# Expert layers reordered: low halves on GpSimd, first layer by token groups with attention's preparation inside it

## The chip, the cores and the metric

One core of a Trainium2 chip runs the whole program. The metric is device time in microseconds: the kernel before took 497.86 us (median of three runs, 497.74 to 500.94). The engines are TensorE (PE in the profile; its weight loads are PEld), VectorE (DVE), ScalarE (ACT), GpSimd (POOL) and SyncE (SP), which issues most transfers. Each works through its own list of instructions in order; they meet only at semaphores.

## The reference

x is (2048 tokens, 128). Three layers follow each other, each on a layer norm of x: an expert layer, an attention layer, and the same expert layer with the same weights again.

```
x = x + 0.5 * ffn(layernorm(x))
x = x + attn(layernorm(x))
x = x + 0.5 * ffn(layernorm(x))

ffn(x):  shared = (silu(x @ sg.T) * (x @ su.T)) @ sd.T
         top 2 of 8 sigmoid(x @ router.T + bias), normalised -> w[t, e]
         combined = sum over e of w[t, e] * ((silu(x @ gate[e]) * (x @ up[e])) @ down[e])
         return shared + combined
```

Inner width is 256. All eight experts are computed for all tokens and weighted (most weights are zero), so with the shared expert there are nine dense experts per layer. The attention layer works in 16 chunks of 128 tokens; it needs, before its first chunk, three products of all tokens: a low-rank projection ("low"), the values and the output gates.

## The kernel before, in words

**Precision by halves.** Every fp32 operand of an expert product is split in two fp16 parts, a high one (a rounded copy) and a low one (the rest), and a product is three fp16 matmuls: high by high, high by low, low by high. So weights, normalised tokens (`xt_hi`, `xt_lo`) and hidden activations (`h_hi`, `h_lo`) each take a pass for the high and a pass for the low part.

**Units.** Tokens come in four groups of 512. A step s is one expert on one group; it has two units (u = 2s + ih), one for each half of the inner width. For a unit, PE does six matmuls of 128x512 into two PSUM banks, gate and up (`unit`, L1231). ACT turns gate into `gate_s` by Silu (L325). DVE multiplies up by `gate_s` into `h32` (`hidden`, L851). ACT writes `h_hi` as a copy of `h32` (L330). The rest `h32 - h_hi` goes to `h_lo` (`rest_of`): on DVE (L857) for most steps, on GpSimd (L559) for the shared expert's. PE then multiplies `h_hi`, `h_lo` by the down weights, in two halves of 12 matmuls of 128x128 (`down_half`, L1210), and DVE adds each half, weighted by the routing weight, to x (`add_half`, L840). All of gate_s, `h32` and the PSUM banks have two buffers: `hidden` of unit u waits until the rest of unit u-2 is written, `unit` u until `hidden` of u-2 is done.

**Order in each queue.** The order is written out by hand for each engine. ACT does, for one unit after the other, Silu, then the copy to `h_hi` (`half`, L318): the Silu of the next unit stands behind the copy of this one. DVE does `add_half`, `hidden`, `rest_of` of the unit before. On PE the down halves follow their unit one to one and a half steps later.

**First layer.** Expert after expert, each over the four groups. Ahead of it come the layer norm of all four groups, their transposes (`turn`, L1176), split (`high`, L302; `low_part`, L770) and the router's products; the top-2 search runs on DVE beside the shared expert's steps. Experts 1 and 2 are split into halves by ACT and DVE, experts 3 to 8 by GpSimd (L583 to L592), which then splits attention's weights and sets its constants (L610 to L651). SP loads an expert as soon as one of three buffers is free.

**Preparation for attention.** After the last expert: layer norm, transposes and, for each group, low projection, values and gates (`prepare`, L1288, L359, L915). GpSimd multiplies the gates by a norm weight (L707).

**Second layer.** It starts while attention's last chunks are finished; then a loop over experts 1 to 8.

Of the kernel before, what the change touches and what calls it, by code (L numbers as in the profile page):

```python
# [15 lines left out]
ALU = mybir.AluOpType  # L16
# [33 lines left out]
BY_ACT = 2  # L50
BY_DVE = (1, 1, 2)
SPF = NG * E

# [35 lines left out]
def macaron_kernel(nc, x_in, consts, w_ffn, w_router, router_bias, w_qkvg, w_low, w_slots, w_out, gnorm, out):  # L89
# [3 lines left out]
    with ExitStack() as ctx:  # L93
# [10 lines left out]
        wsc = sb("wsc", [P, EW])  # L104
# [89 lines left out]
        xt_ps = [bank[6:8] * 2, bank[6:8] * 2, [bank[6]] * 3 + [bank[7]]]  # L194
        router_ps = [bank[5][:, 0:NC * ER], bank[6][:, 0:NC * ER]]

        low_ps, v_ps, g_ps = [b[0:6 * LOW, :] for b in bank[0:2]], bank[2:4], bank[4:6]
# [19 lines left out]
        consts_loaded = sem("consts_loaded")  # L217
# [29 lines left out]
        def _(sp):  # L247
            sp.dma_start(x[:, 0:GT, :], x_d[0]).then_inc(x_loaded[0], 16)
            sp.dma_start(cst[:, :], consts).then_inc(consts_loaded, 16)
            sp.dma_start(wr[:, :], w_router).then_inc(router_loaded, 16)  # L250
            sp.dma_start(rbias[:, :], router_bias).then_inc(router_loaded, 16)
            for g in range(1, NG):
                sp.dma_start(x[:, g * GT:(g + 1) * GT, :], x_d[g]).then_inc(x_loaded[g], 16)
            for e in range(1, E):
                if e == WF:
                    sp.wait_ge(wlo0_done, 1)
                elif e > WF:
                    if e - WF <= BY_ACT:
                        sp.wait_ge(elo_done, e - WF)
                    else:  # L260
                        sp.wait_ge(wscaled, e - WF - BY_ACT)
                sp.dma_start(wf[:, e % WF, :], w_ffn[e]).then_inc(experts_loaded[e], 16)
# [14 lines left out]
        def _(act):  # L277
            act.dma_start(wf[:, 0, :], w_ffn[0]).then_inc(experts_loaded[0], 16)

            def split_first():  # L280

                act.wait_ge(router_loaded, 32)
                act.activation(wr_hi[:, :], wr[:, :], ACT.Copy, scale=WS).then_inc(wr_hi_done, 1)
                act.wait_ge(experts_loaded[0], 16)
                act.activation(w_hi[:, 0, :], wf[:, 0, :], ACT.Copy, scale=WS).then_inc(whi0_done, 1)
# [16 lines left out]
            def high(k, g):  # L302

                act.wait_ge(xt_turned, NG * k + g + 1)
                if k == 1:
                    act.wait_ge(up_done, IH * (NG * (E - 1) + g + 1))
# [6 lines left out]
            def step(f, e, g, first):  # L313

                for ih in range(IH):
                    half(f, e, g, first, ih)

            def half(f, e, g, first, ih):  # L318

                    s = SPF * f + NG * e + g  # L320
                    u = IH * s + ih
                    if not (f == 0 and first and g == 0):
                        act.wait_ge(hmul_done, u - 1)
                    act.wait_ge(gate_done, u + 1)
                    act.activation(gate_s[:, ih, :], gate_ps[ih][:, :], ACT.Silu,  # L325
                                   scale=1.0 / (XS * WS)).then_inc(silu_done, 1)
                    act.wait_ge(hmul_done, u + 1)
                    if not (f == 0 and first):
                        act.wait_ge(down_done, 2 * (s - NG) + 2)
                    act.activation(h_hi[:, g, ih, :], h32[:, ih, :], ACT.Copy).then_inc(hhi_done, 1)  # L330
# [6 lines left out]
            def ffn(f):  # L337
                if f == 0:
                    for g in range(NG):
                        step(f, 0, g, True)  # L340
                        if g == 1:
                            split_expert(1)
                if f:
                    with act.Fori(1, E) as e:
                        for g in range(NG):
                            step(f, e, g, False)
                else:
                    for e in range(1, BY_ACT + 1):
                        for g in range(NG):
                            step(f, e, g, False)  # L350
                            if g == 1 and e < BY_ACT:
                                split_expert(e + 1)
                    with act.Fori(BY_ACT + 1, E - 1) as e:
                        for g in range(NG):
                            step(f, e, g, False)
                    for g in range(NG):
                        step(f, E - 1, g, False)

            def prepare(g):  # L359
# [4 lines left out]
                act.activation(low_st[0:6 * LOW, g * GW:(g + 1) * GW], low_ps[g % 2], ACT.Copy,  # L364
                               scale=1.0 / (XS * WS)).then_inc(S["low_hi_done"], 1)
                act.wait_ge(S["v_projected"], g + 1)
                act.activation(v_all[:, g * GT:(g + 1) * GT, :], v_ps[g % 2][:, :].rearrange("p (c d) -> p c d", d=D), ACT.Copy,
                               scale=1.0 / (XS * WS)).then_inc(S["v_copied"], 1)
                act.wait_ge(S["g_projected"], g + 1)
# [89 lines left out]
            def attn_step(i, n):  # L459
# [21 lines left out]
                if front:  # L481
                    copy_q(*front)

            act.preload_act_table(ACT.Sigmoid)
            apply(0, 0)
            split_first()
            apply(0, 1)
# [1114 lines left out]
```

## Time and profile before

| | |
|---|---|
| runs (3) | 497.86 us median, 497.74 to 500.94 |
| profiled execution | span 498.6 us (this is the time known of it) |
| PE busy | 453.1 us, 91% |
| DVE busy | 419.2 us, 84% |
| ACT busy | 298.6 us, 60% |
| POOL busy | 158.1 us, 32% |
| mean granted TensorE clock | 0.979 of full speed |

A share of busy time is a mean over stages. Cut by stages, the span is: start until the first unit of the first layer (0 to about 20 us), the first layer (to about 175), preparation (to about 191), attention (to about 340, its end mixed with the next stage), the second layer (to about 491) and the last store. PE's busy time counts a matmul until its modelled end, so overlapping matmuls make it look fuller; the distance between starts is what a stage's pace is read from.

### The profile page before, as it was taken

Reading aid. Unit: us, or ns where it says so; the run is one execution under the profiler, and the core shown is the slowest. Engines: PE = TensorE matmul, PEld = TensorE weight load, DVE = VectorE, ACT = ScalarE, POOL = GpSimd, SP = SyncE. Lnnn points to the kernel's source line nnn. Section 1 sums busy time; section 2 is a strip of 40 time slices with the busy share of each in tenths; the row PEclk is TensorE's granted clock in tenths of the full one; section 3 lists DMA queues with packets and bytes.
Section 4 is the critical chain, followed back from the end, with each engine's and each line's share of the span. In section 5 each row is a group of like instructions: output and inputs, shape, how many; then the busy total and the mean of one; then the engine's idle time right before and its main releaser. Section 6 shows DMA issues by size and latency. Waiting matters only on the chain. (4 is left out here: it accounts for less than half of the span.)

```text
span 498.6 us, 12246 instructions
## 1 busy us (share of the span) xinstructions
PE 453.1 (91%) x3935; PEld 317.5 (64%) x3935; DVE 419.2 (84%) x1151; ACT 298.6 (60%) x627; POOL 158.1 (32%) x205
## 2 busy tenths in 40 slices
PE   0799899999999798999999999986988999999996
PEld 0455555666666576779888888863645666666664
DVE  3678999999999964799999999964589999999996
ACT  3655555555556476687878777644745555555553
POOL 2258599800000244345546464534320000000000
PEclk9999999999999989999999999966999999999999
DMA  6000410000000000000000000000000000000002
GB/s 217 32 7 27 140 38 2 0 0 0 0 0 1 1 1 1 1 1 2 0 0 0 0 0 0 1 1 1 1 3 1 1 0 0 0 0 0 0 0 84
DMA packets 6703, 7.06 MB, mean 14 GB/s; under 512 B 818, under 2 KB 5170, under 8 KB 6676
## 3 DMA queue, kind: packets, MB, share of 16 engines
q1 hardware_dynamic: 6532, 6.33, 4.0%
q10 hardware_dynamic: 144, 0.39, 0.2%
q8 instruction: 14, 0.23, 0.2%
q14 instruction: 13, 0.11, 0.1%
HBM read 5.67 MB, written 1.05 MB: 13 GB/s over the span
## 5 line engine op out<-in xcount | busy, mean ns | idle before, releaser
L330 ACT ACTIVATE h_hi<-h 128x512 f16<-128x512 f32 x144 | 90.7, 630 | 132.7 <-DVE h L851 132.7
L851 DVE SCALAR_TENSOR_TENSOR h<-bank,gate_s 128x512 f32<-128x512 f32 x144 | 99.4, 690 | 32.1 <-ACT gate_s L325 27.5
L1226 PE MATMUL bank<-w_hi,h_hi 128*128 (+1 forms) x576 | 105.1, 219 | 13.3 <-DVE h_lo L857 6.7
L1240 PE MATMUL bank<-xt_hi,w_hi 128*128 128x512 f16 x288 | 111.8, 388 | 5.2 <-DVE xt_lo L773 4.2
L1241 PE MATMUL bank<-xt_hi,w_lo 128*128 128x512 f16 x288 | 111.7, 388 | 0.0
L1242 PE MATMUL bank<-xt_lo,w_hi 128*128 128x512 f16 x288 | 111.7, 388 | 0.0
L1226 PE MATMUL bank<-w_hi,h_lo 128*128 (+1 forms) x576 | 104.4, 219 | 0.0
L1226 PE MATMUL bank<-w_lo,h_hi 128*128 (+1 forms) x576 | 104.3, 219 | 0.0
L857 DVE TENSOR_TENSOR h_lo<-h,h_hi 128x512 f16<-128x512 f32 x128 | 92.5, 723 | 0.1
L840 DVE SCALAR_TENSOR_TENSOR x<-bank,wts,x 128x128 f32<-128x128 f32 x288 | 86.4, 342 | 2.0 <-POOL wts L573 1.4
L325 ACT ACTIVATE gate_s<-bank 128x512 f32<-128x512 f32 x144 | 83.6, 581 | 0.0
L1226 PEld LDWEIGHTS bank<-w_hi,h_hi 128*128 128x128 f16 x576 | 56.1, 97 | 38.9 <-DVE h_lo L857 11.3
L1226 PEld LDWEIGHTS bank<-w_lo,h_hi 128*128 128x128 f16 x576 | 56.3, 98 | 11.9
L1226 PEld LDWEIGHTS bank<-w_hi,h_lo 128*128 128x128 f16 x576 | 56.3, 98 | 0.0
L1242 PEld LDWEIGHTS bank<-xt_lo,w_hi 128*128 (+1 forms) x288 | 28.7, 100 | 35.6 <-issue 2.9
L1240 PEld LDWEIGHTS bank<-xt_hi,w_hi 128*128 (+1 forms) x288 | 28.8, 100 | 24.4 <-issue 7.7
L1241 PEld LDWEIGHTS bank<-xt_hi,w_lo 128*128 (+1 forms) x288 | 28.7, 100 | 18.8 <-issue 2.2
L545 POOL TENSOR_SCALAR var_e<-mv 128x4 f32<-128x4 f32 x12 | 3.4, 287 | 90.5 <-issue 68.2
L671 POOL TENSOR_TENSOR state<-state_raw,blocks 128x384 f32<-128x384 f32 x15 | 15.5, 1031 | 45.4 <-PE bank L1431 45.4
L559 POOL TENSOR_TENSOR h_lo<-h,h_hi 128x512 f16<-128x512 f32 x16 | 18.6, 1164 | 28.5 <-ACT h_hi L330 28.5
L394 ACT ACTIVATE qk_t<-bank 96x1024 f16<-96x1024 f16 x16 | 16.3, 1021 | 12.4 <-PE bank L1340 12.4
L298 ACT ACTIVATE xn<-x,shift,rstd 128x128 f32<-128x128 f32 x32 | 13.6, 483 | 13.1 <-DVE shift L760 12.9
(166 smaller groups left out, 828.7 us busy)
## 6 DMA issues: line engine op xcount, KB each, us to landing
wf<-in_w_ffn SPq DMA_DIRECT2D x8, 384.0 KB, 3.4
x<-in_x SPq DMA_DIRECT2D x4, 256.0 KB, 4.7
out_dram<-x SPq DMA_DIRECT2D x4, 256.0 KB, 2.3
cst<-in_consts SPq DMA_DIRECT2D x1, 455.0 KB, 5.0
wf<-in_w_ffn ACTq DMA_DIRECT2D x1, 384.0 KB, 3.9
wqkvg<-in_w_qkvg SPq DMA_DIRECT2D x1, 256.0 KB
wslots<-in_w_slots SPq DMA_DIRECT2D x3, 64.0 KB
wo<-in_w_out SPq DMA_DIRECT2D x1, 64.0 KB
```

What stands on the lines that cost most here:

```text
L325: act.activation(gate_s[:, ih, :], gate_ps[ih][:, :], ACT.Silu, scale=1.0 / (XS * WS)).then_inc(silu_done, 1)
L330: act.activation(h_hi[:, g, ih, :], h32[:, ih, :], ACT.Copy).then_inc(hhi_done, 1)
L394: act.activation(qk_t[0:STACK, p, :, :], qk_t_ps[0:STACK, :].rearrange("p (a t) -> p a t", a=2 * H), ACT.Copy).then_inc(S["qk_t_copied"], 1)
L559: nc.gpsimd.tensor_tensor(h_lo[:, g, ih, :], h32[:, ih, :], h_hi[:, g, ih, :], ALU.subtract).then_inc(hlo_done, 1)
L671: nc.gpsimd.tensor_tensor(state[:, p, :], state_raw[:, :], blocks[:, :], ALU.mult).then_inc(S["state_copied"], 1)
L840: i = nc.vector.scalar_tensor_tensor(x[:, t, :], down_ps[j][:, c % 2 * P:(c % 2 + 1) * P], wts[:, t, e:e + 1] if isinstance(e, int) else w ...
L851: nc.vector.scalar_tensor_tensor(h32[:, ih, :], up_ps[ih][:, :], HS / (XS * WS), gate_s[:, ih, :], ALU.mult, ALU.mult).then_inc(hmul_done, 1)
L857: nc.vector.tensor_tensor(h_lo[:, g, ih, :], h32[:, ih, :], h_hi[:, g, ih, :], ALU.subtract).then_inc(hlo_done, 1)
L1226: i = mm(dst, hp[:, g, ih, c * P:(c + 1) * P], wcols(wp, e, at, D), start=(k == 0), stop=(k == 3 * IH - 1))
L1240: mm(ps[:, :], wcols(w_hi, e, at, P), xt_hi[:, ts], start=True, stop=False)
L1241: mm(ps[:, :], wcols(w_lo, e, at, P), xt_hi[:, ts], start=False, stop=False)
L1242: mm(ps[:, :], wcols(w_hi, e, at, P), xt_lo[:, ts], start=False, stop=True).then_inc(done, 1)
```

## The change

Low halves: every `rest_of` is taken from DVE and put on GpSimd, in both layers. In both layers the down halves of step s-2 now follow the units of step s one to one.

Shared expert: the first layer no longer waits for all four groups. The shared expert's units start when group 0 is ready, and groups 1 to 3 are normalised, transposed and split between its units. The router's products and the search come later (steps 3 to 5). ACT's table for Silu is loaded first; the sigmoid of the router stands at step 3. PE gets filler matmuls ahead of the first transposes.

Order of the first layer: the list `FIRST` gives, for each of 36 steps, expert and group: the shared expert over all groups, then each of experts 1 to 8 on groups 0 and 1, then all eight on group 2, then all eight on group 3. So a group is complete early, and its layer norm and its preparation for attention are put between later steps (`PREP` = 21, 23, 30 for groups 0, 1, 2). Only group 3 is prepared after the layer.

Weights: all eight experts are split by ACT (high, at even steps 2 to 16) and DVE (low, at odd steps 3 to 17). GpSimd splits attention's weights between its rests at steps 7 to 13 and sets attention's constants at step 15. SP loads the identity ahead of the other constants, and attention's weights ahead of experts 4 to 8. PE's, ACT's, DVE's and GpSimd's lists of the first layer are written out without loops.

```diff
+FIRST = ([(0, g) for g in range(NG)] + [(e, g) for e in range(1, E) for g in (0, 1)]
+         + [(e, 2) for e in range(1, E)] + [(e, 3) for e in range(1, E)])
+LAST = [max(s for s in range(SPF) if FIRST[s][1] == g) for g in range(NG)]
+PREP = [LAST[0] + 3, LAST[1] + 4, LAST[2] + 3]
...
+            for e in range(WF + 1, E):
+                sp.wait_ge(elo_done, e - WF)
+                sp.dma_start(wf[:, e % WF, :], w_ffn[e]).then_inc(experts_loaded[e], 16)
```

On ScalarE:

```diff
+            def half(s, slot, ih):
+
+                gate_half(s, ih)
+                high_half(s, slot, ih)
...
+            def first_ffn():
+
+                split_shared()
+                apply(0, 0)
+                high(0, 0)
+                apply(0, 1)
+                gate_half(0, 0)
+                apply(0, 2)
+                high(0, 1)
+                high_half(0, 0, 0)
+                gate_half(0, 1)
+                split_router()
+                high_half(0, 0, 1)
+                high(0, 2)
+                gate_half(1, 0)
+                apply(0, 3)
+                high_half(1, 1, 0)
+                gate_half(1, 1)
+                high(0, 3)
+                high_half(1, 1, 1)
+                for s in range(2, SPF):
+                    half(s, s % NG, 0)
+                    if s % 2 == 0 and 2 <= s <= 2 * (E - 1):
+                        split_expert(s // 2)
+                    if s == 3:
+                        scores(0)
+                    for g in range(NG - 1):
+                        if s == PREP[g] + 1:
+                            apply(1, g)
+                        elif s == PREP[g] + 2:
+                            high(1, g)
+                        elif s == PREP[g] + 3:
+                            low_copy(g)
+                        elif s == PREP[g] + 4:
+                            value_copy(g)
+                    half(s, s % NG, 1)
+                    for g in range(NG - 1):
+                        if s == PREP[g] + 4:
+                            gate_silu(g)
```

On GpSimd:

```diff
+            def first_ffn():
...
+                for s in range(1, SPF):
+                    rest_of(s, s % NG, 0)
...
+                    elif s == 12:
+                        slots_part()
+                    elif s == 13:
+                        slots_low()
+                    elif s == 15:
+                        constants_of_attention(s)
+                    rest_of(s, s % NG, 1)
...
+                    for g in range(NG - 1):
+                        if s == PREP[g]:
+                            tokens(1, g, g + 1)
+                        elif s == PREP[g] + 5:
+                            gates_of(g)
```

On VectorE:

```diff
-            def rest_of(u, g, ih):
-
-                dve.wait_ge(hhi_done, u + 1)
-                nc.vector.tensor_tensor(h_lo[:, g, ih, :], h32[:, ih, :], h_hi[:, g, ih, :],
-                                        ALU.subtract).then_inc(hlo_done, 1)
...
+            def first_ffn():
+
+                moments(0, 0)
+                moments(0, 1)
+                centre(0, 0)
+                split_shared()
+                centre(0, 1)
+                moments(0, 2)
+                low_part(0, 0)
+                hidden(0, 0)
+                centre(0, 2)
+                moments(0, 3)
+                low_part(0, 1)
+                hidden(0, 1)
...
+                for s in range(2, SPF):
+                    hidden(s, 0)
...
+                    add_half(s - 2, *FIRST[s - 2], 0)
+                    if s == 3:
+                        route_z(0)
+                    elif s == 4:
+                        route_best(0)
+                    elif s == 5:
+                        route_sum(0)
+                        route_inverse(0)
+                    if s % 2 == 1 and 2 <= s - 1 <= 2 * (E - 1):
+                        split_expert((s - 1) // 2)
+                    for g in range(NG - 1):
+                        if s == PREP[g]:
+                            moments(1, g)
+                        elif s == PREP[g] + 1:
+                            centre(1, g)
+                    hidden(s, 1)
+                    add_half(s - 2, *FIRST[s - 2], 1)
+                    if s == 4:
+                        route_which(0)
...
+                        if s == PREP[g] + 2:
+                            low_part(1, g)
+                        elif s == PREP[g] + 3:
+                            low_rest(g)
```

On TensorE:

```diff
+            def first_ffn():
+
+                turn(0, 0)
+                pe.wait_ge(whi0_done, 1)
+                for s in range(SPF):
+                    e, g = FIRST[s]
+                    if e and g == 0:
+                        pe.wait_ge(elo_done, e)
+                    unit(s, e, g, 0, None if e else g + 1)
+                    if s < 2:
+                        turn(0, s + 1)
+                    else:
+                        down_half(s - 2, (s - 2) % NG, FIRST[s - 2][0], 0)
+                    if s == 3:
+                        for n in range(NG):
+                            router(0, n)
+                    for n in range(NG - 1):
+                        if s == PREP[n] + 2:
+                            turn(1, n)
+                        elif s == PREP[n] + 3:
+                            low_project(n)
+                        elif s == PREP[n] + 4:
+                            value_project(n)
+                    unit(s, e, g, 1)
...
+                        if s == PREP[n] + 4:
+                            gate_project(n)
```

## Rows read from the trace of the kernel before

**Rows 1.** Groups of instructions by line: busy us, mean ns | idle before, releaser.
```profile
L857 DVE TENSOR_TENSOR h_lo<-h,h_hi 128x512 f16<-128x512 f32 x128 | 92.5, 723 | 0.1
...
L559 POOL TENSOR_TENSOR h_lo<-h,h_hi 128x512 f16<-128x512 f32 x16 | 18.6, 1164 | 28.5 <-ACT h_hi L330 28.5
```

**Rows 2.** Timeline in the second layer: start us, us, engine, line [idle before <-releaser].
```profile
400.44 0.38 PE L1240 MATMUL bank<-xt_hi,w_hi 128*128 128x512 f16 x1
...
401.35 0.60 DVE L840 SCALAR_TENSOR_TENSOR x<-bank,wts,x 128x128 f32<-128x128 f32 x2
...
402.41 0.38 PE L1240 MATMUL bank<-xt_hi,w_hi 128*128 128x512 f16 x1
```

**Rows 3.** Timeline, ACT and DVE in the shared expert's steps.
```profile
26.44 0.58 ACT L325 ACTIVATE gate_s<-bank 128x512 f32<-128x512 f32 x1
...
27.05 0.69 DVE L851 SCALAR_TENSOR_TENSOR h<-bank,gate_s 128x512 f32<-128x512 f32 x1 [1.18 <-ACT gate_s L325]
27.66 0.08 DVE L798 MATCH_VALUE_LOAD top_at<-top,score 128x8 f32 x1
...
28.32 0.58 ACT L325 ACTIVATE gate_s<-bank 128x512 f32<-128x512 f32 x1
...
29.84 0.67 DVE L851 SCALAR_TENSOR_TENSOR h<-bank,gate_s 128x512 f32<-128x512 f32 x1
```

**Rows 4.** Timeline of ACT: first and last Silu of the first layer, one split.
```profile
22.48 0.60 ACT L325 ACTIVATE gate_s<-bank 128x512 f32<-128x512 f32 x1
...
47.49 0.83 ACT L290 ACTIVATE w_hi<-wf 128x768 f16<-128x768 f32 x1
48.23 0.58 ACT L325 ACTIVATE gate_s<-bank 128x512 f32<-128x512 f32 x1
...
168.53 0.58 ACT L325 ACTIVATE gate_s<-bank 128x512 f32<-128x512 f32 x1
```

**Rows 5.** Timeline of DVE at the start: centring, statistics, low half of weights.
```profile
7.84 0.16 DVE L760 SCALAR_TENSOR_TENSOR shift<-mv,rstd 128x4 f32<-128x4 f32 x1 [1.57 <-POOL rstd L547]
...
12.47 0.84 DVE L749 BATCH_NORM_STATS2 stats<-x 128x6 f32<-128x128 f32 x4
13.34 0.38 DVE L753 BATCH_NORM_AGGREGATE mv<-stats 128x2 f32<-128x6 f32 x4
...
15.04 0.95 DVE L732 SCALAR_TENSOR_TENSOR w_lo<-wf,w_hi 128x768 f16<-128x768 f32 x1
```

**Rows 6.** Timeline of ACT at the second layer's router.
```profile
356.13 1.28 ACT L529 ACT_TABLE_LOAD   x1
...
359.04 0.60 ACT L325 ACTIVATE gate_s<-bank 128x512 f32<-128x512 f32 x1
```

**Rows 7.** Timeline of POOL: attention's constants, first and last.
```profile
92.00 1.80 POOL L634 MEMSET low_st<- 32x2048 f16 x1
...
98.03 0.79 POOL L650 CAST ident<-cst 128x128 f16<-128x128 f32 x1
```

**Rows 8.** Timeline of POOL and DVE, two subtractions at once.
```profile
60.52 1.64 POOL L592 TENSOR_TENSOR w_lo<-wsc,w_hi 128x768 f16<-128x768 f32 x1
60.61 2.10 DVE L857 TENSOR_TENSOR h_lo<-h,h_hi 128x512 f16<-128x512 f32 x1
```

**Rows 9.** Timeline from the first layer's end to attention's first DVE instruction.
```profile
174.97 1.26 ACT L298 ACTIVATE xn<-x,shift,rstd 128x128 f32<-128x128 f32 x3 [3.17 <-DVE shift L760]
...
175.37 1.04 POOL L547 TENSOR_TENSOR rstd<-var_e,power 128x4 f32<-128x4 f32 x1
...
182.62 0.60 ACT L367 ACTIVATE v_all<-bank 128x512 f32<-128x512 f32 x1
...
183.53 0.38 PE L1284 MATMUL bank<-xt_hi,wlow_hi 128*96 128x512 f16 x1
...
185.52 0.38 PE L1284 MATMUL bank<-xt_hi,wlow_hi 128*96 128x512 f16 x1
...
191.12 0.42 DVE L932 TENSOR_TENSOR rope_c<-bank,cst 128x256 f32<-128x256 f32 x1 [1.45 <-PE bank L1286]
```

More of the change, by code:

```diff
@@ L311, in high, with gate_half, high_half @@
                                scale=XS).then_inc(xt_hi_done, 1)
[L313 to L330, printed above, removed]
+            def gate_half(s, ih):
+                u = IH * s + ih
+                if not (isinstance(s, int) and s == 0):
+                    act.wait_ge(hmul_done, u - 1)
+                act.wait_ge(gate_done, u + 1)
+                act.activation(gate_s[:, ih, :], gate_ps[ih][:, :], ACT.Silu,
+                               scale=1.0 / (XS * WS)).then_inc(silu_done, 1)
+            def high_half(s, slot, ih):
+                u = IH * s + ih
+                act.wait_ge(hmul_done, u + 1)
+                if not (isinstance(s, int) and s < NG):
+                    act.wait_ge(down_done, 2 * (s - NG) + 2)
+                act.activation(h_hi[:, slot, ih, :], h32[:, ih, :], ACT.Copy).then_inc(hhi_done, 1)
+            def half(s, slot, ih):
+                gate_half(s, ih)
+                high_half(s, slot, ih)
             def scores(f):
@@ L335, in scores, with low_copy @@
                 act.preload_act_table(ACT.Silu)
[L337 to L359, printed above, removed]
+            def low_copy(g):
                 act.wait_ge(S["low_turned"], g + 1)
@@ L373, in slots_exponent, with second_ffn @@
+            def second_ffn():
+                with act.Fori(1, E) as e:
+                    for g in range(NG):
+                        for ih in range(IH):
+                            half(SPF + NG * e + g, g, ih)
             def slots_exponent(c, p, n):
@@ L611, in _ @@
[L611 to L622 removed]
+            rows = slice(0, SLOT_ROWS)
@@ L843, in add_half, with hidden @@
                 i.then_inc(added, 1)
-            def hidden(f, u, ih, first):
+            def hidden(s, ih):
+                u = IH * s + ih
                 dve.wait_ge(silu_done, u + 1)
                 dve.wait_ge(up_done, u + 1)
-                if not first:
+                if not (isinstance(s, int) and s == 0):
                     dve.wait_ge(hlo_done, u - 1)
@@ new lines, in second_step, with second_ffn @@
+            def second_step(s, e, g, e2):
+                for ih in range(IH):
+                    hidden(s, ih)
+                    add_half(s - 2, e if g >= 2 else e2, (g - 2) % NG, ih)
+            def second_ffn():
+                second_step(SPF + NG, 1, 0, 0)
+                route_sum(1)
+                route_inverse(1)
+                second_step(SPF + NG + 1, 1, 1, 0)
+                route_share(1)
+                route_pick(1)
+                routed(1, 8)
+                for g in range(2, NG):
+                    second_step(SPF + NG + g, 1, g, 0)
+                with dve.Fori(2, E) as e:
+                    for g in range(NG):
+                        second_step(SPF + NG * e + g, e, g, e - 1)
@@ L1277, in keep_busy, with second_ffn @@
+            def second_ffn():
+                with pe.Fori(1, E) as e:
+                    for g in range(NG):
+                        s = SPF + NG * e + g
+                        for ih in range(IH):
+                            unit(s, e, g, ih)
+                            down_half(s - 2, (g - 2) % NG, e if g >= 2 else e - 1, ih)
+                for g in (NG - 2, NG - 1):
+                    for j in range(2):
+                        down_half(SPF + NG * (E - 1) + g, g, E - 1, j)
             def keep_busy(ps, count):
```

564 lines of the change are left out of this document (250 added, 314 removed).

## The prediction

> **What bounds the kernel now.** I read the page's stages first, then the timelines, because a share of busy time mixes stages. In the second layer's loop six wide matmuls and twelve narrow ones per unit follow each other without a hole: the first matmul of one unit starts at 400.44, of the next at 402.41 [rows 2]. So PE's own pace is 1.97 us per unit, and 71 units take 139.9. The first layer runs from its first Silu at 22.48 to its last at 168.53, 146.05 [rows 4]: also PE's pace, with some 6 us of stalls in it.
>
> Close below lies a second loop. ACT's Silu at 26.44 releases DVE's product at 27.05, which had waited 1.18 for it; ACT's copy follows, and only then the next Silu, at 28.32 [rows 3]. Here DVE was idle and PE ahead, so 1.88 is the shortest distance of two units that this chain allows: Silu, product, copy, Silu. It has 0.09 per unit to spare against PE, 6.4 over the layer. Anything put on ACT between a copy and the next Silu, or on DVE beyond its free time, lengthens the chain by its full duration until those 6.4 are used up. That is what decides this change.
>
> **Low halves.** They take 0.72 each on DVE and 1.16 on GpSimd [rows 1]. DVE gets 0.72 per unit free, but neither loop above contains that instruction, so the pace of the loops doesn't change: I cost the gain in the steady state at nothing, since PE sets it. Does the longer rest become a wait? `hidden` of unit u needs the rest of u-2: the copy ends about when the next Silu starts, 28.32 - 27.05 = 1.27 after the product's start [rows 3]; with 0.2 of hand-over and 1.16 for the rest that is 2.6, against two units, 3.76. The rest is covered with 1.1 to spare; an extra piece of work on GpSimd between two rests is covered up to about 2 us (that and the 0.7 per unit for which GpSimd is free). At the end of the second layer nothing covers it: +0.44. In that layer's opening one `hidden` stands directly behind the search instead of behind an `add_half` too (0.60 [rows 2]): about -0.5. Together 0, bounds -1 and +1.
>
> **Start.** The first group's centring is ready at 7.84 as before [rows 5]. DVE then needs 0.6 for it, 0.95 for the shared expert's low weights, 0.6 for the second centring, 0.84 + 0.38 for the third group's statistics [rows 5] and one 512 wide operation, like the 0.69 of [rows 3], for the low tokens: 12.0. PE has done the high products meanwhile; one more matmul and hand-over, an estimate of 0.8, and the first Silu starts at 12.8 instead of 22.48: **-9.7**. Bounds -9 and -11 (an earlier landing can't pull it before DVE's list).
>
> **The first layer.** 71 units of the chain take 71 x 1.88 = 133.5. The extras on it, walking the four lists against each other:
>
> Steps 0 and 1: Silu and copy are interleaved with layer norm, transposes and splits of groups 1 to 3, each of which waits for DVE's statistics. My walk gives Silus at 12.8, 16.8, 19.3, 22.2 and 24.05, so 11.25 for four units instead of 7.5: +3.75.
>
> Weights: eight ACT splits stand between a copy and a Silu, each moves the Silu by 48.23 - 47.49 = 0.74 [rows 4]: +5.9. Their low parts stand between two products on DVE: 0.61 + 0.60 + 0.86 = 2.07 instead of 1.88, +0.2 for each of the six not covered by another delay: +1.2.
>
> When a split and a rest meet, one waits: the subtraction of [rows 8] took 2.10 instead of 0.72, until the other engine's was over. On my walk GpSimd is between two rests when most splits start; the collisions and GpSimd's weight splits that delay it cost +1.3, bounds 0 and 8 x 1.16 = 9.3. The Trainium skill ("SBUF — State Buffer", section "SBUF: two separate sides") says that a VectorE operation with two SBUF inputs and a GpSimd operation that reads SBUF lock each other out for a whole instruction. By that rule, which these rows agree with, the 9.3 is the most that eight splits can lose.
>
> Router at step 3: load of the sigmoid's table, sigmoid, load of Silu's table: 359.04 - 356.13 = 2.9 [rows 6], and 0.2 of waiting: +3.1. Search at steps 4 and 5: 16 pairs take 29.84 - 27.66 = 2.2 [rows 3]; behind a product and an `add_half` the next product waits 1.5 longer, the sums in the next step 0.65: +2.15.
>
> Attention's constants stand between the two rests of step 15 and last from 92.00 to 98.82, 6.8 [rows 7], less 0.4 for a zero tile that DVE now sets: 6.4. Two are covered; `hidden` of unit 33 waits the rest, and behind it ACT, then PE: +4.4, bounds 0 (if the covers were larger) and 6.4.
>
> Between step 18 and 20 PE sets the pace: +0.5 (six times 0.09).
>
> Preparation inside the layer, groups 0 and 1 (steps 21 to 27). GpSimd takes up the layer norm's root (1.04, and 0.3 before it [rows 9]) only behind the rest of step 21's second unit, 6.6 after that step began on PE; DVE's centring and behind it three ACT operations (1.26 [rows 9]) stand in front of the next Silu and wait for it. One Silu is thereby 2.6 late. Later each group puts four more ACT operations of about 0.5 to 0.6 [rows 9] between copies and Silus, and PE works 1.99 per group on its products (185.52 - 183.53 [rows 9]), waiting for DVE's low rest once. The walk gives 35.35 for these 14 units instead of 26.3: +9.0. Group 2 (steps 30 to 35): 26.0 for 11 units instead of 20.7: +5.3. Between them PE's pace: +0.3.
>
> Sum: 3.75 + 5.9 + 1.2 + 1.3 + 3.1 + 2.15 + 4.4 + 0.5 + 9.0 + 5.3 + 0.3 = 36.9, so 170.4 from first to last Silu instead of 146.05: **+24.3**. Bounds: PE's own work alone would be 139.9 + 3 x 1.99 + about 4 (an estimate for transposes and router) = 150, so +4; the collisions at their worst, +32.
>
> **Tail to attention.** Before, 191.12 - 168.53 = 22.6 [rows 4, 9]. Now only group 3 is left: from the last Silu 0.6 to the product, 0.7 to the copy, 0.7 to the rest, 1.2 rest, 2.2 for two down halves and four additions, 1.2 statistics [rows 5], 1.5 root, 1.4 centring and ACT, 2.6 transpose, high and low tokens, 0.9 low projection, three ACT operations of 0.6, 0.85 to DVE's first instruction of attention: 15.3. **-7.3**, bounds -5 and -8. This is all that moving the preparation takes from the tail.
>
> **Transfers.** Attention's weights now stand ahead of experts 4 to 8 in SP's list, but step 7, which needs them, comes near 50 us; expert 4 is loaded behind the split of expert 1 (step 3) for a split at step 8. I cost both at nothing, covered by four steps.
>
> **Sum.** -9.7 + 24.3 - 7.3 + 0 = +7.3. Attention itself is not touched. The walk is in the profiled execution's time, whose span of 498.6 stands 0.15% above the median of 497.86; I take the median: 505.
>
> **Rivals.** *PE stays the bound of the first layer* (faster). Then the layer takes 150: 505 - 20 = 485. For it speaks that DVE loses 92.5 us of work [rows 1] and that PE, not DVE, set the pace over most of the layer; against it that the extras stand in ACT's list, where 6.4 is to spare and 37 is needed. Decided by whether the Silus' distance in steps 2 to 17 stays at 1.97. Chance 0.15.
>
> *The stalls are half as long* (no change). If the constants hide behind the covers and the preparation costs half (7 less), or PE's two buffers swallow part of each delay, about 9 go: 496. For it: my walk adds delays in a row that may overlap. Chance 0.22.
>
> *Every split meets a rest* (slower still): 8 us more, 513. The place is DVE's low split at odd steps, the price 1.16 each, and it decides if GpSimd falls behind and never idles between steps 3 and 17. By the skill's rule named above this is its full price. Chance 0.05.
>
> *The chain of Silu, product and copy takes over from PE*, my forecast: chance 0.58.
>
> **Numbers.** One per cent, what a measurement can tell from no change, is 493 to 503. Forecast and third rival are slower by more (0.63), the second is within (0.22), the first faster (0.15). The range leaves out the first rival and the third's end: 494 to 512, which takes in -2 and +3 for start and tail and 6 to 7 either way for the stalls.
>
> **What would show it.** First Silu near 13; Silus about 2.1 us apart in steps 7 to 14, with PE idle before its wide matmuls and released by DVE's `h`; one hole of 4 us or more in DVE and PE at step 16 or 17, behind the constants; Silus 2.4 apart in steps 21 to 27; last Silu near 183; attention starting about 8 us later than before; the second layer's loop unchanged at 1.97. Wrong if Silus stay at 1.97 through the splits, or if the layer's last Silu comes before 170.

## The result and the profile after

The changed kernel takes **510.71 us** (median of 4 runs, 510.26 to 512.53) against 498.38 for the kernel before on the same chip: ratio 1.0244, 95% interval 1.0212 to 1.0276. Slower, as forecast (505, range 494 to 512), 5 to 6 us beyond the likeliest value and near the upper end of the range. A second measurement gave 510.50, ratio 1.0248 (1.0211 to 1.0286). The profiled execution has a span of 510.7, against 498.6 before.

Stages are read from the Silus (start of the first, start of the last) and from attention's first instruction on DVE, `rope_c`. "Distance n" is the time from the start of Silu n-1 to the start of Silu n, where Silu n belongs to unit n. Line 326 of the changed kernel is the Silu, 335 the copy, 919 the product, 581 the rest on GpSimd. First the two ends of the first layer, the router and the weights' splits between them, answering [rows 3, 4, 6] (start us, us, engine, line):

```profile
13.59 0.60 ACT L326 ACTIVATE gate_s<-bank 128x512 f32<-128x512 f32 x1 [2.07 <-PE bank L1315]
...
30.79 0.63 ACT L335 ACTIVATE h_hi<-h 128x512 f16<-128x512 f32 x1 [0.76 <-DVE h L919]
31.44 1.28 ACT L344 ACT_TABLE_LOAD   x1
32.74 0.31 ACT L344 ACTIVATE score<-score_z 128x128 f32<-128x128 f32 x1
33.06 1.28 ACT L345 ACT_TABLE_LOAD   x1
34.36 0.60 ACT L326 ACTIVATE gate_s<-bank 128x512 f32<-128x512 f32 x1
...
59.07 0.63 ACT L335 ACTIVATE h_hi<-h 128x512 f16<-128x512 f32 x1 [0.78 <-DVE h L919]
59.61 0.83 ACT L297 ACTIVATE w_hi<-wf 128x768 f16<-128x768 f32 x1
60.34 0.58 ACT L326 ACTIVATE gate_s<-bank 128x512 f32<-128x512 f32 x1
61.68 0.63 ACT L335 ACTIVATE h_hi<-h 128x512 f16<-128x512 f32 x1 [0.76 <-DVE h L919]
62.21 0.58 ACT L326 ACTIVATE gate_s<-bank 128x512 f32<-128x512 f32 x1
...
187.48 0.60 ACT L326 ACTIVATE gate_s<-bank 128x512 f32<-128x512 f32 x1
```

Each copy waits 0.76 for the product, and the next Silu stands behind it: 62.21 - 60.34 = 1.87, the chain of the forecast. A split between copy and Silu lies in it in full.

The largest single stall is the constants of attention, between the rests of step 15 (GpSimd, then DVE), answering [rows 7]:

```profile
91.05 1.80 POOL L651 MEMSET low_st<- 32x2048 f16 x1
...
96.72 0.29 POOL L668 CAST ident<-cst 128x128 f16<-128x128 f32 x1
96.97 2.27 POOL L581 TENSOR_TENSOR h_lo<-h,h_hi 128x512 f16<-128x512 f32 x2
...
98.27 0.69 DVE L919 SCALAR_TENSOR_TENSOR h<-bank,gate_s 128x512 f32<-128x512 f32 x1 [5.30 <-POOL h_lo L581]
```

And this is what no term of the forecast held, the counterpart of [rows 8]: a rest on GpSimd and the layer norm's small shift on DVE (four numbers per partition, from which ACT centres the tokens). It happens twice the same way and once more for group 2.

```profile
121.30 1.04 POOL L569 TENSOR_TENSOR rstd<-var_e,power 128x4 f32<-128x4 f32 x1
122.32 1.16 POOL L581 TENSOR_TENSOR h_lo<-h,h_hi 128x512 f16<-128x512 f32 x1
122.38 1.11 DVE L837 SCALAR_TENSOR_TENSOR shift<-mv,rstd 128x4 f32<-128x4 f32 x1 [1.00 <-POOL rstd L569]
123.53 1.26 ACT L305 ACTIVATE xn<-x,shift,rstd 128x128 f32<-128x128 f32 x3 [2.00 <-DVE shift L837]
124.70 0.57 ACT L326 ACTIVATE gate_s<-bank 128x512 f32<-128x512 f32 x1
```

The shift takes 1.11 us, where the same instruction took 0.16 [rows 5]: it starts 0.06 behind a rest and ends with it, and ACT's three normalisations and the next Silu wait. The groups of DVE's weight splits and of these shifts between 60 and 180 us (busy us, mean ns):

```profile
L814 DVE SCALAR_TENSOR_TENSOR w_lo<-wf,w_hi 128x768 f16<-128x768 f32 x5 | 4.8, 963 | 0.0
L837 DVE SCALAR_TENSOR_TENSOR shift<-mv,rstd 128x4 f32<-128x4 f32 x3 | 3.3, 1113 | 2.7 <-POOL rstd L569 2.7
```

These five splits, which the forecast had feared for, are not stretched (of all eight one is, the second: 1.81). They start ahead of the rest, and the rest is the one that pays, 1.66 instead of 1.16, here behind a split from 89.02 to 89.97:

```profile
89.33 1.66 POOL L581 TENSOR_TENSOR h_lo<-h,h_hi 128x512 f16<-128x512 f32 x1 [0.54 <-ACT h_hi L335]
```

The tail, answering [rows 9], as timeline and in windows (length, busy time of PE, PEld, DVE, ACT, POOL, granted clock):

```profile
192.12 2.76 PE L1368 MATMUL bank<-zero 128*128 128x384 f16 x16
197.25 0.65 PE L1263 MATMUL bank<-cst,xn 128*128 128x128 f32 x4 [2.36 <-ACT xn L305]
...
199.31 0.66 PE L1372 MATMUL bank<-xt_hi,wlow_hi 128*96 128x512 f16 x1 [0.76 <-DVE xt_lo L850]
...
205.32 0.42 DVE L1019 TENSOR_TENSOR rope_c<-bank,cst 128x256 f32<-128x256 f32 x1 [3.14 <-PE bank L1374]
```

```profile
195.00:197.00 2.00, 0.00 (x0) 0.00 (x0) 0.42 (x2) 1.07 (x3) 0.70 (x1) 1.00 0.00 0
197.00:199.00 2.00, 1.30 (x8) 0.78 (x8) 0.43 (x1) 0.79 (x2) 0.00 (x0) 0.89 0.00 0
199.00:201.00 2.00, 1.69 (x7) 0.96 (x8) 0.26 (x1) 0.13 (x1) 0.00 (x0) 0.50 0.00 0
```

Last, answering [rows 1], the low halves' group and, answering [rows 2], the second layer's pace:

```profile
L581 POOL TENSOR_TENSOR h_lo<-h,h_hi 128x512 f16<-128x512 f32 x144 | 169.6, 1178 | 130.2 <-ACT h_hi L335 129.9
```

```profile
413.58 0.38 PE L1309 MATMUL bank<-xt_hi,w_hi 128*128 128x512 f16 x1
...
415.55 0.38 PE L1309 MATMUL bank<-xt_hi,w_hi 128*128 128x512 f16 x1
```

The stages of all kernels, from one profiled execution each (us):

| kernel | first layer, first to last Silu | tail to attention | second layer, first to last Silu | span | median of runs | ratio to before |
|---|---|---|---|---|---|---|
| before | 146.05 | 22.59 | 151.60 | 498.6 | 498.38 | 1 |
| changed | 173.89 | 17.84 | 151.36 | 510.7 | 510.71 | 1.0244 |
| changed, again | 174.09 | 17.02 | 151.36 | 508.1 | 510.50 | 1.0248 |
| silu_ahead | 169.60 | 17.34 | 151.55 | 507.3 | 508.95 | 1.0180 |
| const_spread | 171.94 | 16.54 | 151.53 | 507.9 | 508.69 | 1.0201 |
| rest_after_shift | 169.70 | 16.40 | 152.18 | 507.6 | 509.05 | 1.0204 |
| split_early | 172.64 | 16.81 | 151.04 | 506.1 | 508.28 | 1.0198 |
| root_early | 166.51 | 16.57 | 151.42 | 502.3 | 504.41 | 1.0144 |
| tail_busy | 172.05 | 15.48 | 151.60 | 506.0 | 509.59 | 1.0223 |
| low_on_dve | 174.46 | 16.93 | 151.29 | 511.9 | 513.16 | 1.0281 |
| all_chain | 161.86 | 15.48 | 151.04 | 495.3 | 498.51 | 1.0004 |
| all_ahead | 158.71 | 15.72 | 151.33 | 492.7 | 495.09 | 0.9926 |
| ahead_dve | 161.77 | 16.06 | 151.50 | 498.5 | 499.59 | 1.0021 |

A run's time is some 1.8 us longer than its span, and the profiled execution is not always the median one. The ratio is to the kernel before as it ran beside each kernel (its medians there: 498.38 to 499.14). The intervals of the ratios are 0.0024 to 0.0053 to either side. Single changes of 1 to 3 us are therefore judged by their place in the trace; the totals of the single repairs overlap with the changed kernel's, except root_early's.

### The profile page after: what moved, and what is told of

It reads as the page before. It is cut to its first block and busy times, and to the rows that moved or that the text cites. A ratio compares the mean times of both kernels' runs of the same rounds, so it can differ in the third digit from the quotient of the medians.

```text
span 510.7 us, 11998 instructions
## 1 busy us (share of the span) xinstructions
PE 460.5 (90%) x3953; PEld 322.3 (63%) x3953; DVE 349.6 (68%) x1034; ACT 303.7 (59%) x630; POOL 275.8 (54%) x314
## 5 line engine op out<-in xcount | busy, mean ns | idle before, releaser
L581 POOL TENSOR_TENSOR h_lo<-h,h_hi 128x512 f16<-128x512 f32 x144 | 169.6, 1178 | 130.2 <-ACT h_hi L335 129.9
L1295 PE MATMUL bank<-w_hi,h_hi 128*128 128x128 f16 (+1 forms) x576 | 105.0, 221 | 5.3 <-POOL h_lo L581 3.7
L1295 PE MATMUL bank<-w_lo,h_hi 128*128 128x128 f16 (+1 forms) x576 | 104.9, 220 | 0.0
L1295 PE MATMUL bank<-w_hi,h_lo 128*128 128x128 f16 (+1 forms) x576 | 104.8, 220 | 0.0
L1315 PEld LDWEIGHTS bank<-xt_lo,w_hi 128*128 128x128 f16 (+1 forms) x288 | 28.8, 100 | 37.3 <-issue 3.3
L1309 PEld LDWEIGHTS bank<-xt_hi,w_hi 128*128 128x128 f16 (+1 forms) x288 | 28.7, 100 | 37.2 <-issue 8.1
L1312 PEld LDWEIGHTS bank<-xt_hi,w_lo 128*128 128x128 f16 (+1 forms) x288 | 28.8, 100 | 18.8 <-issue 1.9
L305 ACT ACTIVATE xn<-x,shift,rstd 128x128 f32<-128x128 f32 x28 | 12.0, 484 | 18.8 <-DVE shift L837 18.8
L1368 PE MATMUL bank<-zero 128*128 128x384 f16 x90 | 19.4, 368 | 1.1 <-DVE zero L1191 1.1
L1522 PE MATMUL bank<-p_t,vslot_t 128*128 128x128 f32 x128 | 18.7, 292 | 0.8 <-DVE p_t L1091 0.8
```

The costliest lines, as they stand in the source:

```text
L581: nc.gpsimd.tensor_tensor(h_lo[:, slot, ih, :], h32[:, ih, :], h_hi[:, slot, ih, :], ALU.subtract).then_inc(hlo_done, 1)
L1295: i = mm(dst, hp[:, slot, ih, c * P:(c + 1) * P], wcols(wp, e, at, D), start=(k == 0), stop=(k == 3 * IH - 1))
L1309: mm(ps[:, :], wcols(w_hi, e, at, P), xt_hi[:, ts], start=True, stop=False)
L1312: mm(ps[:, :], wcols(w_lo, e, at, P), xt_hi[:, ts], start=False, stop=False)
L1315: mm(ps[:, :], wcols(w_hi, e, at, P), xt_lo[:, ts], start=False, stop=True).then_inc(done, 1)
L1368: mm(ps[:, 0:HM + 4 * DK], zero16[:, 0:P], zero16[:, :], start=True, stop=True)
```

## Experiments

**silu_ahead.** Does the chain set the pace, and what stands behind it?

```diff
-    half(s, s % NG, 0)          # Silu, copy
+    gate_half(s, 1)             # the next unit's Silu
+    high_half(s, s % NG, 0)     # then this unit's copy
     ... splits, sigmoid, preparation ...
-    half(s, s % NG, 1)
+    gate_half(s + 1, 0)
+    high_half(s, s % NG, 1)
```

> From step 2 of the first layer on, ScalarE issues the Silu of the next unit ahead of the copy of this one; nothing is added or left out. Theory (the prediction's: the loop Silu, product, copy, Silu sets the pace and whatever stands between a copy and the next Silu lengthens it): ScalarE's wait for the product (0.78 us a unit) then lies beside a Silu, and most of the inserted work rides in it. TensorE is busy for 159 us of the 13 to 190 us stretch, so the first layer falls from 173.9 us (first to last Silu) to 158 to 165, the whole to 496 to 502. Rival 1 (TensorE's added work sets the pace): nothing moves, 509 to 512. Rival 2 (GpSimd's low half, for which the product two units later waits, becomes the next link, because the copy now comes 0.6 us later): at most 4 us are won, 506 to 510.

Measured: first layer 169.6, between the theory's number and rival 1; the whole, 508.95, is far from the theory's 496 to 502 and inside Rival 2's 506 to 510. The views of waits between 14 and 190 us (waiting instruction, releaser: us in total, times, longest), changed kernel, then this one:

```profile
ACT h_hi L335 <- DVE h L919: 62.1, 70, 4.7
...
DVE h L919 <- POOL h_lo L581: 6.7, 2, 5.3
...
ACT gate_s L326 <- PE bank L1315: 2.9, 3, 2.1
```

```profile
ACT gate_s L326 <- PE bank L1319: 57.0, 54, 3.4
...
DVE h L923 <- POOL h_lo L585: 12.7, 7, 5.4
ACT h_hi L335 <- DVE h L923: 6.8, 6, 3.5
```

ACT waited for the product, now it waits for PE: the chain was the bound, and it is gone. But little is won by it. Over units 13 to 33, with five splits, the changed kernel takes 93.75 - 51.61 = 42.14, what the forecast said of the splits; this one takes 91.19 - 49.66 = 41.53, and PE's own pace would be 20 x 1.97 = 39.4. What is left are stalls that begin on GpSimd and DVE, and Rival 2 has a share: seven products wait for a rest, where it had been two. GpSimd's work comes later now: six of the eight splits of DVE start while a GpSimd instruction runs and take 1.17 to 2.10 instead of 0.95. My expectation was too good because it took PE's busy time for the time without any stall.

**const_spread.** The constants in six pieces:

```diff
-    elif s == 15:
+    elif 14 <= s <= 19:         # one piece per step
         constants_of_attention(s)
```

> Attention's constants, filled by GpSimd in one block between the two low halves of step 15, are filled in six pieces of at most about 1 us in steps 14 to 19. Theory: the product that waited 5.3 us for that low half doesn't any more, the Silu distance of 5.78 us at step 15 falls to about 2, and the pieces hide in GpSimd's idle 0.8 us a unit: the first layer is 3.5 to 4.5 us shorter, the whole 506 to 507. Rival (the product's wait was slack that TensorE takes back, since it had work queued): 0 to 1 us, 510.

Measured: the Silu distance at unit 34 falls from 5.78 to 1.87, the -3.9 of the theory, but the first layer, 171.94, is only 2 us shorter. Two stretches give part of it back. The pieces push the rests of steps 14 and 16 back, so that two splits start behind a rest, at 88.61 and 97.72, and take 1.73 and 1.45 instead of 0.95: distances 32 and 36 are 2.76 and 2.49 instead of 1.98 and 2.16. Net, units 31 to 42 take 23.19 against 26.19: -3.0. And 1.4 come back at unit 51, whose Silu waits for PE. PE had waited 2.23 us for DVE's `low_st` before, and behind that wait its granted clock is 0.70 from 134 to 136 and 0.50 from 136 to 138; in the changed kernel it stays at 1.00 behind the same wait of 2.22. A row of DVE and a window of this kernel (columns as in the tail's windows):

```profile
88.61 1.73 DVE L822 SCALAR_TENSOR_TENSOR w_lo<-wf,w_hi 128x768 f16<-128x768 f32 x1
...
136.00:138.00 2.00, 2.00 (x12) 1.39 (x10) 0.17 (x1) 1.51 (x3) 1.16 (x1) 0.50 0.00 0
```

**rest_after_shift.** Is the 1.11 us the meeting?

```diff
+    if s - 1 in PREP:
+        pool.wait_ge(shift_done, NG + PREP.index(s - 1) + 1)
     rest_of(s, s % NG, 0)
```

> After each of the three norms of attention's preparation in the loop, GpSimd lets VectorE's small shift (128x4) pass before it starts its next low half. Theory (the shift's 1.11 us against 0.16 us elsewhere is the two engines' meeting at memory, with the low half that starts 0.06 us before it): the three shifts take 0.16 us, the three Silu distances of 5.0 to 5.1 us fall by about 0.9 each, the whole by 2.5 to 2.9 us to 508. Rival (the shift is long because it comes right behind the root, whatever GpSimd does next): shift stays at 1.1 us, the low half only starts later, 510 to 511.

Measured, timeline and group (busy us, mean ns) of this kernel:

```profile
121.06 0.16 DVE L839 SCALAR_TENSOR_TENSOR shift<-mv,rstd 128x4 f32<-128x4 f32 x1 [0.99 <-POOL rstd L569]
...
121.30 1.19 POOL L581 TENSOR_TENSOR h_lo<-h,h_hi 128x512 f16<-128x512 f32 x1 [0.28 <-DVE shift L839]
```

```profile
L839 DVE SCALAR_TENSOR_TENSOR shift<-mv,rstd 128x4 f32<-128x4 f32 x3 | 0.5, 163 | 2.7 <-POOL rstd L569 2.7
```

All three shifts fall to 0.16, the three distances from 5.14, 5.00, 5.00 to 4.18, 4.06, 4.05. The theory holds to 0.1 us in these three places; the whole, 509.05, is too noisy to show it. The Trainium skill ("SBUF — State Buffer", section "SBUF: two separate sides") has this lock-out for a whole instruction; the trace agrees, 1.11 against 0.16, and shows that the waiting instruction may be as small as four numbers per partition. (Another 1.3 us between units 1 and 14 differ from the changed kernel's profile. They are in kernels with other edits as well, such as root_early and tail_busy, and the clock differs there, see split_early; so they are not this one's.)

**low_on_dve.** One part undone:

```diff
 hidden(s, ih)
+rest_of(IH * s + ih - 1, ...)   # on VectorE, the unit before
 add_half(s - 2, ...)
```

> One part undone: the low halves of the first layer from step 2 on and of the second layer's experts 1 to 8 go back to VectorE, in the order that the kernel before had (product, low half of the unit before, additions); the rest of the change stays. Prediction: the second layer's 151.4 us (first to last Silu) stay within 1 us. First layer: VectorE gets 0.68 us more a unit (0.69 + 0.61 + 0.68 = 1.98), the weights' splits and the preparation no longer fit beside it, 170 to 182 us against 173.9, the whole 506 to 520. Rival (GpSimd's low halves, 1.18 us and stretched by meetings, are what made the first layer long): 150 to 156 us there, the whole 488 to 494.

Measured: second layer 151.29 against 151.36, the forecast's zero for the steady state. First layer 174.46 against 173.89, so the rival's 150 to 156 is out. But the equal sum hides two sides. Without low halves on GpSimd the constants delay no product (distance 34 is 1.87 instead of 5.78) and the shifts meet nothing (0.15 us; distances 45, 49 and 63 are 3.70, 4.13 and 3.69 instead of 5.14, 5.00 and 5.00): 7.5 us less. The rest of the layer loses about as much: units 13 to 33 alone, where DVE has low halves and splits, take 45.76 instead of 42.14. The tail of the second layer, from its last Silu, gets 511.9 - 502.42 = 9.5 instead of 510.7 - 502.60 = 8.1.

**split_early.** DVE's split ahead of the search:

```diff
-    if s % 2 == 1 and 2 <= s - 1 <= 2 * (E - 1):     # mid of the odd step
-        split_expert((s - 1) // 2)
     ...
     add_half(s - 2, *FIRST[s - 2], 1)
+    if s % 2 == 0 and s <= 2 * (E - 1):              # end of the even step
+        split_expert(s // 2)
```

> VectorE's part of each expert's weight split moves half a step forward, to the end of the even step (ahead of the search in step 4); nothing else. Theory: TensorE waited 3.9 us at step 6 for the low half of expert 2's weights, which stood behind the search on VectorE; that wait falls under 1 us, the distances of units 11, 12 and 13 (3.28, 3.75, 3.85 us) fall by about 2 in sum, the whole to 508.5 to 509.5. Rival (the search delays the products themselves, so TensorE would wait for them instead): at most 0.5 us, 510.

Waits between 34 and 56 us, changed kernel, then this one:

```profile
PE bank L1309 <- DVE w_lo L814: 3.9, 1, 3.9
...
PE bank L1309 <- DVE h L919: 1.6, 2, 1.2
```

```profile
PE bank L1309 <- DVE h L919: 4.5, 5, 2.1
```

The wait for the weights is gone, and most of it has turned into waits for the products, as the rival said: distances 11 to 13 are 9.46 in sum instead of 10.88, but 10.03 in kernels without this edit, such as root_early and tail_busy. So 0.6 of the expected 2 are the edit's. The other 0.8 go with the clock. The lists of root_early and tail_busy are the changed kernel's up to there, and PE waits 3.9 us for the weights in all three; behind that wait the granted clock is 0.52 in the changed kernel (0.50 in its second profile) and 1.00 in the other two. The windows of the changed kernel and of root_early (columns as before):

```profile
46.00:52.00 6.00, 5.79 (x24) 2.92 (x25) 4.12 (x10) 2.98 (x5) 3.61 (x5) 0.52 0.24 66
```

```profile
46.00:52.00 6.00, 6.00 (x55) 3.78 (x54) 4.66 (x12) 3.20 (x6) 3.57 (x5) 1.00 0.20 66
```

That the clock makes the 0.8 is read from these rows (wide matmuls of 0.63 instead of 0.38 us); no run changes it alone, and why it fell in one kernel and not in the other is open.

**root_early.**

```diff
+    if s == PREP[g]:
+        tokens(1, g, g + 1)     # root
     rest_of(s, s % NG, 1)
-    if s == PREP[g]:
-        tokens(1, g, g + 1)
```

> GpSimd takes the root of the three norms in the loop ahead of the second low half of its step, not behind it. Theory (the centring waits for a root that stands behind a low half, and then meets the next low half): no wait and no meeting are left, each of the three Silu distances of 5.0 to 5.1 us falls to 3.2 to 3.6 (1.88 and ScalarE's three normalisations, 1.3), the whole by 4.5 to 5.5 to 505 to 506. Rival (the shift still meets a low half, now another one): 4.2 to 4.5 us each, the whole 508 to 509.

Measured: shift 0.15 us with no wait before it, distances 3.10, 3.50 and 3.09, and 504.41 us (503.52 to 508.48), ratio 1.0144 (1.0103 to 1.0185). Wait and meeting together were worth 2.04 + 1.50 + 1.91 = 5.45 in the three places.

**all_chain and all_ahead.** The repairs together, the constants now largely at the start of the program, without and with the Silu ahead.

```diff
+constants_at_start()            # zeros, blocks, ones32 before the first root
 first_ffn()
 ...
-keep_busy(bank[0], 16)
+keep_busy(bank[0], 29)
 turn(1, 3)
-keep_busy(bank[0], 4)
+keep_busy(bank[0], 7)
```

> All the repairs that leave ScalarE's order as it is: attention's constants at the start of the program, where GpSimd waits for the input, and in steps 14 to 16; the root early and the low half behind the shift; the split half a step forward; 29 and 7 idle matmuls in the tail in place of 16 and 4. Theory: -3.9 (constants), -5 (norms), -2 (split), and in the tail, where the clock had fallen to half from 199 us on, -2: 496 to 499, first layer 162 to 165 us, tail 14.5 to 16. Rival (TensorE's own work, 159 us busy there, holds some of it): first layer 167 or more, 501 to 504.

> The same repairs, and the Silu of the next unit ahead of the copy. Theory (what is left beside TensorE's work is ScalarE's chain): the first layer goes to what TensorE is busy there, 158 to 161 us, the whole to 491 to 495, under the kernel before. Rival (with TensorE at 1.97 us a unit in most units the chain has only 0.15 us a unit left to give, and the copies that come later delay GpSimd): within 1.5 us of the kernel with the repairs alone.

Measured: 498.51 (ratio 0.9979 to 1.0028) and 495.09 (0.9901 to 0.9950); first layer 161.86 and 158.71. Both fall within 0.2 us of where the theory had them. all_ahead beats the kernel before, by 0.5 to 1%. What is left of its first layer, as windows of busy time from first to last Silu (columns as in the tail's windows), this kernel, then the kernel before:

```profile
13.70:172.40 158.70, 151.88 (x1385) 96.87 (x1384) 111.79 (x322) 100.09 (x181) 105.95 (x104) 0.98 0.05 15
```

```profile
22.50:168.50 146.00, 140.79 (x1244) 86.71 (x1242) 132.27 (x332) 81.12 (x144) 60.84 (x56) 1.00 0.06 19
```

Of the 12.7 us that the layer is longer than before, PE is busy for 11.1: transposes, router and three groups' projections, which lay outside it before, and a granted clock of 0.98 instead of 1.00. The three shifts meet a rest again in all_ahead (1.12, 1.07 and 0.92 us; 0.15 in all_chain), but distances 45 to 51 and 63 to 66 are at most 2.65 there, where the changed kernel has 5.00 to 5.14, so a meeting costs little in this order. Once the chain has slack again, the Silu order is worth 3.15 us, not a rounding.

**tail_busy.** The idle matmuls alone.

> In the tail of the first layer 29 and 7 idle matmuls stand in place of 16 and 4; nothing else. Theory (TensorE stands idle for 2.4 us before the turn of the last group, its granted clock is 0.50 from there, and its three low projections at 0.63 us and 24 projections at 0.11 us apart take twice their time on the chain to attention): the granted clock stays at 1.00, the projections take half, the tail (last Silu to attention's first instruction on VectorE) goes from 16.4 to 17.8 us to 15.3 to 15.8, the whole to 508 to 509.5. Rival (the chain there is ScalarE's and VectorE's copies, and idle matmuls push the turn back): no gain, 510 to 511.

Timeline of this kernel; the changed kernel's stands above:

```profile
190.35 4.88 PE L1368 MATMUL bank<-zero 128*128 128x384 f16 x29
195.47 0.66 PE L1263 MATMUL bank<-cst,xn 128*128 128x128 f32 x4 [0.25 <-ACT xn L305]
195.97 1.30 PE L1368 MATMUL bank<-zero 128*128 128x384 f16 x7
197.54 0.42 PE L1372 MATMUL bank<-xt_hi,wlow_hi 128*96 128x512 f16 x1 [0.27 <-DVE xt_lo L850]
```

The tail is 15.48 against 17.84 and 17.02, the 15.3 of the forecast. The median moved by 0.9, which the runs can't tell from nothing.

**ahead_dve.** all_ahead with the low halves on DVE (without the wait for the shift).

> The repairs and the Silu ahead of the copy, with the low halves of both layers (from step 2, and experts 1 to 8) on VectorE as in the kernel before. Theory (VectorE, free of them, is what lets the weights' splits and the preparation ride in the loop): VectorE's 119 us of work in the first layer become about 119 + 68 x 0.68 = 165, more than TensorE's 159, so the first layer takes 166 to 173 us against 158.7, the whole 500 to 508. Rival (where the low halves run doesn't matter, as in the second layer): 158 to 161, the whole 492 to 496.

Measured: 161.77 and 499.59 (ratio 0.9992 to 1.0050). My number was wrong. The layer is 4 us under my 166 to 173 and nearer to the rival's 158 to 161; the whole is just under my 500 and 3.6 above the rival's 496. DVE's busy time in the layer is 144.5, not 165: without the low halves it is 111.8 in all_ahead's layer, for which I took 119, and its instructions overlap.

```profile
92.66 0.70 DVE L930 SCALAR_TENSOR_TENSOR h<-bank,gate_s 128x512 f32<-128x512 f32 x1
93.26 0.70 DVE L936 TENSOR_TENSOR h_lo<-h,h_hi 128x512 f16<-128x512 f32 x1
93.86 0.63 DVE L918 SCALAR_TENSOR_TENSOR x<-bank,wts,x 128x128 f32<-128x128 f32 x2
94.38 0.70 DVE L930 SCALAR_TENSOR_TENSOR h<-bank,gate_s 128x512 f32<-128x512 f32 x1
```

The durations give 2.03 for a unit, the starts 94.38 - 92.66 = 1.72, under PE's 1.97. In this order low halves on GpSimd are worth some 3 us in the first layer; in the changed kernel's order low_on_dve showed nothing in the sum.

**after_again** is the second measurement of the changed kernel in the table.

> The changed kernel once more, beside these two on one chip, to have its own profile twice: 509 to 511, first layer 172 to 174 us, tail 16.4 to 17.8.

## Why the prediction was right, and where it was short

- **Low halves, 0:** right. The second layer's loop is unchanged at 415.55 - 413.58 = 1.97, and low_on_dve shows the same from the other side. The +0.44 at its end did not come: 510.7 - 502.60 = 8.1 from the last Silu to the end, 498.6 - 490.43 = 8.2 before.
- **Start, -9.7:** measured 22.48 - 13.59 = 8.9, just outside its bounds of -9 and -11. The sum of DVE's durations left out a wait: 0.93 for the second group's root.
- **Steps 0 and 1, 11.25 for four units:** 24.98 - 13.59 = 11.39. **Weights, 0.74 and 0.2 per split:** units 17 to 21, one split on each engine, take 68.71 - 60.34 = 8.37 against 4 x 1.88 + 0.94 = 8.46. **Router, +3.1:** 34.36 - 29.45 = 4.91, so +3.03. **Constants, +4.4:** 5.78 - 1.88 = +3.9, and const_spread and all_chain show them removable.
- **Search, +2.15:** mis-sized. Units 8 to 14 take 53.77 - 36.25 = 17.5 where 6 x 1.88, two splits and the search give 14.9. DVE's split there met a rest (1.81 us instead of 0.95) and so did the picking of the weights (1.45 instead of 0.49); expert 2's low weights, behind the search, came 3.9 us late for PE. Of the 2.6 too much some 1.1 go with the clock behind that wait (see split_early): from unit 11 to unit 14 it is 53.77 - 44.01 = 9.8 here and 8.6 in root_early and tail_busy.
- **Preparation, 35.35 and 26.0:** 152.91 - 115.35 = 37.56 and 187.48 - 160.77 = 26.71, over by 2.2 and 0.7: the three shifts that met a rest, 0.95 each, shown by rest_after_shift.
- **Collisions, +1.3 with the place "DVE's low splits":** the mechanism was right, the place was not. Seven of the eight splits keep their 0.95 to 0.98; a split that starts ahead of the rest makes the rest longer, and the rest's 0.5 is covered. The victims were the one split of step 5 and small instructions that start behind a rest, which I had priced at their own length. So the third rival, 1.16 for every split, is out in this order of ACT; in silu_ahead's six of the eight do wait for GpSimd.
- **Tail, -7.3:** 17.84 instead of 22.59, -4.75 (-5.6 in the second profile). The prediction's terms add up to 15.65, not 15.3, which is 0.35 of the difference. PE has no matmul from 195 to 197, and its granted clock, 1.00 until then, is 0.89 from 197 to 199 and 0.50 (1.2 instead of 2.4 GHz) from 199 on; three low projections take 0.63 to 0.66 each. With idle matmuls up to there the clock stays at 1.00 and the tail is 15.48.
- **Rivals.** *PE stays the bound* (485): out, Silus are 2.6 apart at splits and silu_ahead turns ACT's wait over to PE. But its 150 for PE's own work was near: in the best order here, all_ahead, PE is busy for 151.9 of the layer's 158.7. So 12.7 of the +27.8 were won back by no order tried, and most of them are PE's work. *Stalls half as long* (496): out, they came a little longer than walked.

Sum in the profiled executions: -8.9 + 27.8 - 4.8 = 14.1, less 1.8 in attention (145.92 instead of 147.71 up to the second layer's first Silu; the same kernel's second profile has 143.96, so that is scatter and no merit of the forecast) and 0.2 in the second layer: +12.1, against +7.3. What fell short is the first layer (+3.5: search +2.6 and preparation +2.9, less some 2 that collisions and DVE's weight parts did not cost where I had put them) and the tail, mostly its clock (+2.5). The signs that were named came, but for those that hang on these sums: Silus in steps 21 to 27 are 2.7 apart, not 2.4, the last Silu stands at 187.48 instead of near 183, and attention starts 14.2 us later than before, not 8.

## What to carry over

Before work is moved between instructions of a loop, name the loop that is second, and its slack: here 0.09 us per unit lay between TensorE's pace and the chain of Silu, product and copy, and everything inserted went into that chain. Put the next unit's Silu ahead of this unit's copy, keep fills out of a producer's queue, and put the one small instruction on which a chain hangs (root, shift) ahead of the long one, not behind it. Take an engine's load from distances of starts, not from a sum of durations.

## What the runs showed of the hardware

- A VectorE instruction with two operands from memory that starts behind a GpSimd subtraction waits until that is over, at all three sizes seen: 1.11 instead of 0.16 us for 128x4, 1.45 instead of 0.49 (silu_ahead, no rest beside it) for two of 128x128, 1.81 instead of 0.95 for 128x768. Who starts first keeps its time: a rest behind a split takes 1.66 instead of 1.16. The products, one operand of which comes from a bank, kept their 0.69 us. So the engines meet at memory too, and not only at semaphores, as the beginning of this text has it.
- Consecutive VectorE instructions overlap by about 0.1 us: 0.70 long, 0.60 apart.
- The granted clock fell from 1.00 to 0.50 (2.4 and 1.2 GHz) at some pauses of TensorE and not at others of the same length. At 2.36 us in the tail it fell in both profiles of the changed kernel; it was still 1.00 in the 2 us without a matmul (195 to 197) and fell when work had begun again. At 3.9 us in step 6 it fell in these two profiles as well, and not in root_early and tail_busy. At 2.2 us before unit 51 it fell in const_spread and not in the changed kernel. With idle matmuls up to the next real one the low projections took 0.38 to 0.42 us instead of 0.63 to 0.66.
